# Attention with a mixture-of-experts branch: value products two at a visit, and an earlier negation of row maxima

## Chip, core and metric

The kernel runs on one core of one Trainium2 chip. The metric is the device time of one execution in microseconds (us), and lower is better.

## What is computed

The input x is 4 x 1024 tokens of 128 channels in float32. It is layer-normalised, and the result goes to two branches that are added to x.

```python
xn = _layernorm(x)
x = x + attention(xn) + experts(xn)

# attention: 16 heads of 8 channels
q, k, v = proj(Wq, bq), proj(Wk, bk), proj(Wv, bv)
attn = q @ k.T / sqrt(8) + alibi          # alibi depends on the key position
p = softmax(where(causal, attn, min))
out = (p @ v) @ Wo + bo

# experts: the best 2 of 8 for each token, weighted by a softmax over the two
h = silu(x @ Wg[e]) * (x @ Wu[e]);  y = h @ Wd[e] / sqrt(12)
```

## The kernel before, in words

Attention is done in 16 groups (G), each of one batch row and 4 heads. Queries and keys are split into three bf16 parts that are stacked along the contraction, so that one bf16 matmul gives a float32 score. A group is worked through twice.

**The maxima pass.** TensorE forms score chunks with queries on the partitions (`chunk`, L1400), and VectorE reduces each over the keys to a row maximum (`read_chunk`, L1159 where a causal bias is added, L1164 elsewhere). The maxima are transposed by TensorE (`transpose_maxima`, L1411), negated by ScalarE (`negate_maxima`, L856), split into three bf16 parts by GpSimd (`split_maxima`, L692 to L699) and put by three DMAs on SyncE's queue into three rows of the query operand (`place_maxima`, L513). So the second pass gets scores with the maximum already subtracted.

**The probability pass.** TensorE forms scores with keys on the partitions (`scores`, L1429, three PSUM banks in rotation), ScalarE takes the exponential into SBUF (`exponentials`, L888), GpSimd zeroes the upper triangle of diagonal tiles (L744), and TensorE multiplies by the values (`products`, L1447). The values of one head, with a column of ones for the denominator, are 32 columns wide. The four heads of a group go to four column tiles of the array and accumulate in one PSUM bank (bank 6). ScalarE copies this bank out at the end of each query half (`take_out`, L879).

**Units and turns.** Either pass has 12 units. In the probability pass, units 0 to 3 are the key tiles of the first query half (512, 384, 256 and 128 query columns), units 4 to 7 the full tiles of the second half (512 columns each), and units 8 to 11 its diagonal tiles (512, 384, 256, 128). A unit takes one to four PSUM fills, by its width. That makes 38 fills a group in both passes (FILLS). TensorE's program is a loop over these 38 turns i: in turn i of group g it issues chunk i of group g + 1, then score fill i + 3 of group g (AHEAD is 3), then whatever value products stand at this turn. The constant `PRODUCTS_AT` has for each unit the turn of its products (38 and more is the next group's turn less 38). I call the value products of one turn a visit.

**What holds the order.** A chunk, a maxima transpose and some rarer work share four PSUM banks in rotation (TURN_BANKS). The turn order is chunk 0, chunk 1, the second half's transpose (after turn 1), chunks 2 to 18, the first half's transpose for the next group (after turn 18), chunks 19 to 37. An entry waits until the entry four places before it has been read. So chunk 5 waits for the negation of the second half's maxima, the transpose after turn 18 waits for the read of chunk 15, chunk 19 for that of chunk 16, chunk 20 for chunk 17, chunk 21 for chunk 18, chunk 22 for the negation, and chunk 23 for chunk 19. Score fill j waits for exponential j - 3. Probabilities have four buffers, so the first exponential of unit u waits for the products of unit u - 4. The products of unit 0 also wait until ScalarE has copied out the second half of the group before (`take_out`, after the exponential 5). GpSimd's order in a group is: zero unit 0 (it waits for exponential 3), split the second half's maxima, zero unit 1, and so on. Score fill 11, the first of the second half, waits for the three DMAs of these maxima.

After the groups, 71 tiles of routed tokens go through the expert matrices, three matmul stages a tile.

Of the kernel before, what the change touches and what calls it, by code (L numbers as in the profile page):

```python
# [125 lines left out]

PRODUCTS_AT = (5, 7, 10, 14, 18, 23, 27, 31, 37, 37, 37, 40)
LATE_MAXIMA, EARLY_MAXIMA = 1, 18  # L130


# [89 lines left out]
def build(nc, x, Wq, bq, Wk, bk, Wv, bv, Wo, bo, Wr, Wg, Wu, Wd, out):  # L222
# [10 lines left out]
    with ctx:  # L233
# [544 lines left out]
        def _(act):  # L778
# [72 lines left out]
            def negate_maxima(g, hf):  # L851

                act.wait_ge(s_chunk, filled("maxima", g, hf))
                if g:
                    act.wait_ge(s_mt, 2 * g + hf - 1)
                nc.scalar.mul(negated[hf][:, :], ps[0:HG * QT, bank_of("maxima", g, hf), 0:P], -1.0  # L856
                              ).then_inc(s_negated, 1)
# [16 lines left out]
            def take_out(g, hf):  # L874

                act.wait_ge(s_pv, g * UNITS + (4 if hf == 0 else UNITS))
                if g:
                    act.wait_ge(s_taken[hf], g * TAKEN)
                nc.scalar.copy(ot[hf][:, :], ps[:, 6, :]).then_inc(s_ocopy, 1)  # L879

            def exponentials(g, j):

                u, h, heads = SCORES[j]
                n = HALF - prob_unit(u)[2]
                if h == 0 and (g or u >= PROBS):
                    act.wait_ge(s_pv, g * UNITS + u - PROBS + 1)
                act.wait_ge(s_score, g * FILLS + j + 1)
                nc.scalar.activation(prob[u % PROBS][:, h:h + heads, 0:n],  # L888
                                     ps[:, score_bank(g, j), 0:heads * n].rearrange("p (c t) -> p c t", c=heads),
                                     ACT.Exp).then_inc(s_exp, 1)  # L890

            for g in range(G):
                for j in range(FILLS):
                    exponentials(g, j)
                    if (g, j) == (COUNT_GROUP, COUNT_AT):
                        act.wait_ge(s_gap, 1)
                        nc.scalar.activation(rs[:, 4, :], rs[:, 3, :], ACT.Exp).then_inc(s_gap_exp, 1)
                    if j == 4:
                        negate_maxima(g, 1)
                    if j == 5 and g:  # L900
                        take_out(g - 1, 1)
                    if j == 18:
                        take_out(g, 0)
                    if j == 21 and g + 1 < G:
                        negate_maxima(g + 1, 0)
# [398 lines left out]
        def _(pe):  # L1304
# [129 lines left out]
            def products(g, u):  # L1434


                hf, kt, q0, diagonal = prob_unit(u)
                if diagonal:
                    pe.wait_ge(s_causal, g * 8 + (u + 1 if u < 4 else u - 3))
                else:  # L1440
                    pe.wait_ge(s_exp, exps_of(g, u))
                if u == 0:
                    pe.wait_ge(s_vcopy, g + 1)
                if u == 4 or u == 0 and g:
                    pe.wait_ge(s_ocopy, g * 2 + (u == 4))
                for h in range(HG):
                    last = nc.tensor.matmul(ps[32 * h:32 * h + 32, 6, q0:HALF], vs[g % 2][:, kt, h, :],  # L1447
                                            prob[u % PROBS][:, h, 0:HALF - q0],

                                            start=(kt == 0),  # L1450
                                            stop=(kt == (QT - 1 if hf == 0 else BT - 1)))
                last.then_inc(s_pv, 1)
# [38 lines left out]
            for g in range(G):  # L1491
                ahead = g + 1 < G
                for i in range(FILLS):
# [13 lines left out]
                    for u in range(UNITS):  # L1507
                        if PRODUCTS_AT[u] == i + FILLS and g:
                            products(g - 1, u)
                        if PRODUCTS_AT[u] == i:  # L1510
                            products(g, u)
# [3 lines left out]
            for u in range(UNITS):  # L1515
                if PRODUCTS_AT[u] >= FILLS:
                    products(G - 1, u)
# [68 lines left out]
```

## Time and profile before

| | |
|---|---|
| median of 3 runs | 709.75 us (708.32 to 710.8) |
| the profiled execution, its own time | 708.52 us |
| span from its first to its last instruction | 706.8 us |
| mean granted TensorE clock | 0.981 |
| TensorE matmul busy | 95% of the span |
| VectorE busy | 80% |
| ScalarE busy | 60% |
| GpSimd busy | 43% |

Busy time of TensorE is modelled, and its matmuls overlap: a 512-column matmul is shown as 0.38 us, while the next one starts 0.22 us after it. Distances between starts are therefore what to read. In the rows below, a timeline row that ends in xN merges N instructions of one form, and its duration runs from the first start to the last end. Engine names are PE for TensorE matmuls, PEld for its weight loads, DVE for VectorE, ACT for ScalarE, POOL for GpSimd and SPq for SyncE's queue. The value products are float32, and each is recorded as two instructions, so a unit of four heads is x8.

### The profile page before, as it was taken

The page shows a single profiled execution, that of the slowest core. Times are in us where ns is not written, and L with a number is a line of the kernel's source. Part 1 is how long each engine was busy: PE and PEld are TensorE (multiplying, and loading weights), DVE is VectorE, ACT ScalarE, POOL GpSimd, SP SyncE. Part 2 cuts the span into 40 slices and gives each one's busy share as a digit, 9 for nine tenths or more (in the row PEclk, how much of TensorE's full clock was granted, in tenths as well). Part 3 has the DMA queues.
Part 4 walks back from the last instruction along what each step waited for, and adds up shares of the span by engine and source line. Part 5 has one row for each costly group of instructions (what it writes and reads, how often), then busy time and mean ns, then how long its engine had stood idle before and what let it go on. Part 6 is the DMA issues. An engine that isn't in the chain of part 4 may idle for free.

```text
span 706.8 us, 17621 instructions
## 1 busy us (share of the span) xinstructions
PE 669.9 (95%) x5588; PEld 416.0 (59%) x5589; DVE 567.5 (80%) x1785; ACT 421.9 (60%) x877; POOL 307.4 (43%) x446
## 2 busy tenths in 40 slices
PE   8789999999999999999999999999999999999970
PEld 6565344344344344344344344346999999999960
DVE  7888999999998999999999999963766666666636
ACT  4546777777777777777777777786333333333320
POOL 2262563563233565565565564531333333333330
PEclk9899999999999999999999999999999999999995
DMA  9651663563644433455443345222522222222219
GB/s 209 184 160 48 141 142 87 185 138 89 199 114 119 130 119 104 128 154 138 124 121 100 115 118 133 91 96 48 116 47 48 54 46 49 50 51 49 48 39 349
DMA packets 115108, 79.14 MB, mean 112 GB/s; under 512 B 59696, under 2 KB 99120, under 8 KB 114912
## 3 DMA queue, kind: packets, MB, share of 16 engines
q1 hardware_dynamic: 108368, 65.00, 36.4%
q0 software_dynamic: 4608, 9.71, 4.2%
q10 hardware_dynamic: 2064, 3.58, 1.7%
q8 instruction: 36, 0.59, 0.4%
q14 instruction: 32, 0.26, 0.1%
HBM read 45.00 MB, written 32.84 MB: 110 GB/s over the span
## 4 chain that ended last, share of the span: by engine, by line
PE 79%; DVE 7%; DMA 4%; issue 3%; ACT 3%; POOL 3%; SPq 1%; POOLq 0%; DVEq 0%; ACTq 0%
PE ps L1538 18%; PE ps L1447 17%; PE ps L1400 17%; PE ps L1429 14%; PE ps L1548 9%; DVE junk L1159 2%; DMA qs<-mt 2%; DMA xn_all<-routed 2%; POOL prob_sb L744 1%; ACT prob_sb L888 1%; PE ps L1340 1%; PE ps L1461 1%; DVE mx L1164 1%; PE ps L1349 1%; DVE prob_sb L965 1%
## 5 line engine op out<-in xcount | busy, mean ns | idle before, releaser
L888 ACT ACTIVATE prob_sb<-ps 128x512 f32<-128x512 f32 (+1 forms) x608 | 306.2, 577 | 106.4 <-PE ps L1429 80.3
L1159 DVE CUSTOM_DVE_ANT_0 junk<-ps,causal_sb 128x256 bf16<-128x256 f32 (+3 forms) x512 | 219.9, 484 | 27.8 <-PE ps L1400 24.6
L1429 PE MATMUL ps<-qs,ks 103*128 103x128 bf16 (+4 forms) x1152 | 224.3, 273 | 2.3 <-DMA qs<-mt 1.4
L1400 PE MATMUL ps<-ks,qs 75*128 75x512 bf16 (+3 forms) x768 | 223.9, 329 | 1.3 <-ACT row_x L856 0.6
L1164 DVE TENSOR_REDUCE mx<-ps 128x1 f32<-128x512 f32 x256 | 158.6, 680 | 5.3 <-PE ps L1400 4.8
L1447 PE MATMUL ps<-prob_sb,vs 128*32 128x512 f32 (+3 forms) x1536 | 156.8, 496 | 0.1
L744 POOL TENSOR_SCALAR_AFFINE_SELECT prob_sb<-prob_sb 128x512 f32<-128x512 f32 x128 | 80.1, 638 | 174.7 <-ACT prob_sb L888 174.7
L1400 PEld LDWEIGHTS ps<-ks,qs 75*128 75x128 bf16 x768 | 70.3, 98 | 123.7 <-DVE mx L1164 44.5
L1429 PEld LDWEIGHTS ps<-qs,ks 78*128 78x128 bf16 (+1 forms) x1152 | 101.0, 98 | 64.3 <-ACT prob_sb L888 9.6
L1538 PE MATMUL ps<-row_out_all,qs 128*128 128x128 f32 x1136 | 138.4, 275 | 0.0
L1538 PEld LDWEIGHTS ps<-row_out_all,qs 128*128 128x128 f32 x1136 | 132.5, 192 | 0.2 <-issue 0.2
L771 POOL DMA_INDIRECT routed<-row_out_all,y_idx x71 | 68.7, 967 | 126.7 <-DVE y_idx L1278 103.5
L1267 DVE TENSOR_TENSOR prob_sb<-ps,prob_sb 128x512 f32<-128x512 f32 x71 | 49.1, 692 | 64.7 <-ACT prob_sb L913 46.8
L919 ACT ACTIVATE row_out_all<-ps,row_meta 128x128 f32<-128x128 f32 x71 | 26.1, 367 | 88.2 <-PE ps L1548 88.2
L1548 PE MATMUL ps<-weights,prob_sb 128*128 x568 | 75.1, 275 | 0.0
L724 POOL DMA_INDIRECT slots<-xn_all,slot_of x64 | 63.5, 993 | 16.0 <-issue 15.5
L1548 PEld LDWEIGHTS ps<-weights,prob_sb 128*128 128x128 f32 x568 | 69.1, 192 | 0.2 <-issue 0.2
L1447 PEld LDWEIGHTS ps<-prob_sb,vs 128*32 128x32 f32 x1536 | 33.6, 108 | 51.6 <-issue 28.3
L913 ACT ACTIVATE prob_sb<-ps 128x512 f32<-128x512 f32 x71 | 42.4, 597 | 35.7 <-PE ps L1538 35.7
L1197 DVE COPY qs<-weights 128x1024 f32 x71 | 49.1, 693 | 6.1 <-issue 1.9
L1206 DVE STREAM_TRANSPOSE row_out_all<-row_x 128x128 f32<-128x128 f32 x71 | 21.3, 301 | 0.0
L1159 DVE DVE_READ_ACCUMULATOR2_ANT mx<- 128x1 f32 x256 | 21.0, 82 | 0.0
(147 smaller groups left out, 389.8 us busy)
## 6 DMA issues: line engine op xcount, KB each, us to landing
qs<-q_split SPq DMA_DIRECT2D x96, 96.0 KB
ks<-k_split SPq DMA_DIRECT2D x96, 96.0 KB
results<-ot SPq DMA_DIRECT2D x32, 256.0 KB, 2.4
slots<-padrow SPq DMA_DIRECT2D x9, 520.0 KB, 7.8
row_x<-slots SPq DMA_DIRECT2D x144, 32.0 KB
q_split<-attn SPq DMA_DIRECT2D x10, 256.0 KB, 3.1
weights<-in_L_ffn_Wg SPq DMA_DIRECT2D x8, 256.0 KB, 3.0
weights<-in_L_ffn_Wu SPq DMA_DIRECT2D x8, 256.0 KB, 3.5
```

Of the source, the lines that this page charges most:

```text
L724: pool.indirect_dma_start(slots[:, :], bass.IndirectOffsetOnAxis(ap=slot_of[:, n, r:r + 1], axis=0), xn[:, n, :], None).then_inc(s_scatter ...
L744: nc.gpsimd.affine_select(out=first, in_=first, compare_op=ALU.is_ge, fill=0.0, base=0, pattern=[[0, HG], [1, P]], channel_multiplier=-1). ...
L771: pool.indirect_dma_start(routed[:, :], bass.IndirectOffsetOnAxis(ap=y_idx[s % 4][:, :], axis=0), y_out[s % 2][:, :], None).then_inc(s_rou ...
L888: nc.scalar.activation(prob[u % PROBS][:, h:h + heads, 0:n], ps[:, score_bank(g, j), 0:heads * n].rearrange("p (c t) -> p c t", c=heads), ...
L1159: ins = nc.vector.tensor_tensor_reduce(out=junk[bank][:, k * n:(k + 1) * n], in0=src, in1=causal_sb[:, HALF - n:HALF], scale=1.0, scalar=N ...
L1164: ins = nc.vector.tensor_reduce(dst[:, at:at + 1], src, AX.X, ALU.max)
L1197: nc.vector.tensor_copy(wgu[s % 2][:, :].rearrange("p (w x) -> p w x", w=2), both[:, :, bass.ds(e * HID, HID)]).then_inc(s_wgu, 1)
L1400: last = nc.tensor.matmul(ps[:, bank_of("chunk", g, i), k * n:(k + 1) * n], qs[g % 2][0:ROW_MAX, qt // QT, h + k, (qt % QT) * P:(qt % QT + ...
L1429: last = nc.tensor.matmul(ps[:, score_bank(g, j), k * n + lo - q0:k * n + hi - q0], ks[g % 2][0:rows, kt // QT, h + k, (kt % QT) * P:(kt % ...
L1447: last = nc.tensor.matmul(ps[32 * h:32 * h + 32, 6, q0:HALF], vs[g % 2][:, kt, h, :], prob[u % PROBS][:, h, 0:HALF - q0],  start=(kt == 0) ...
L1538: last = nc.tensor.matmul(ps[:, 2 * w + s % 2, j * P:(j + 1) * P], wgu[s % 2][:, at:at + P], row_t[s % 2][:, :], start=True, stop=True)
L1548: last = nc.tensor.matmul(ps[:, 6 + s % 2, 0:C], hid[s % 2][:, j * P:(j + 1) * P], wd_sb[:, bass.ds(e * HID + j * C, C)], start=(j == 0), ...
```

## The change

Products of units 2 and 3 are both done in turn 14, those of 4 and 5 in turn 23, and those of 6 and 7 in turn 31. ScalarE negates the second half's maxima after exponential 2, where it did so after exponential 4.

```diff
-PRODUCTS_AT = (5, 7, 10, 14, 18, 23, 27, 31, 37, 37, 37, 40)
+PRODUCTS_AT = (5, 7, 14, 14, 23, 23, 31, 31, 37, 37, 37, 40)
...
                     if (g, j) == (COUNT_GROUP, COUNT_AT):
                         act.wait_ge(s_gap, 1)
                         nc.scalar.activation(rs[:, 4, :], rs[:, 3, :], ACT.Exp).then_inc(s_gap_exp, 1)
-                    if j == 4:
+                    if j == 2:
                         negate_maxima(g, 1)
                     if j == 5 and g:
                         take_out(g - 1, 1)
```

## Rows read from the trace of the kernel before

**Rows 1.** The page, busy time: us, share of the span, instructions.
```profile
PE 669.9 (95%) x5588; PEld 416.0 (59%) x5589; DVE 567.5 (80%) x1785; ACT 421.9 (60%) x877; POOL 307.4 (43%) x446
```

**Rows 2.** The waits, whole run: us in total, times, longest.
```profile
PEld ps L1411 <- DVE mx L1164: 6.1, 15, 0.6
...
PEld ps L1429 <- DMA qs<-mt: 3.2, 5, 0.9
```

**Rows 3.** Timeline of TensorE, end of group 8's turns and start of group 9's.
```profile
303.70 2.14 PE L1447 MATMUL ps<-prob_sb,vs 128*32 128x512 f32 x24
305.78 0.39 PE L1400 MATMUL ps<-ks,qs 75*128 75x512 bf16 x1
...
306.62 0.27 PE L1411 MATMUL ps<-ident,mx_all 128*16 128x128 f32 x1
...
308.79 1.06 PE L1447 MATMUL ps<-prob_sb,vs 128*32 128x512 f32 x8
...
311.46 0.39 PE L1400 MATMUL ps<-ks,qs 75*128 75x256 bf16 x2
```

**Rows 4.** The same timeline, turns 10 to 37 of group 9.
```profile
312.88 0.64 PE L1447 MATMUL ps<-prob_sb,vs 128*32 128x256 f32 x8
313.46 0.39 PE L1400 MATMUL ps<-ks,qs 75*128 75x512 bf16 x1
...
317.42 0.27 PE L1411 MATMUL ps<-ident,mx 128*16 128x128 f32 x1
...
318.62 0.39 PE L1400 MATMUL ps<-ks,qs 75*128 75x512 bf16 x1
...
320.59 0.38 PE L1429 MATMUL ps<-qs,ks 78*128 78x512 bf16 x1
320.90 1.06 PE L1447 MATMUL ps<-prob_sb,vs 128*32 128x512 f32 x8
321.90 0.39 PE L1400 MATMUL ps<-ks,qs 75*128 75x512 bf16 x1
...
325.94 0.33 PE L1400 MATMUL ps<-ks,qs 75*128 75x384 bf16 x1
...
327.37 0.34 PE L1400 MATMUL ps<-ks,qs 75*128 75x384 bf16 x1
...
329.99 2.14 PE L1447 MATMUL ps<-prob_sb,vs 128*32 128x512 f32 x24
```

**Rows 5.** Timeline of VectorE in group 9, with the idle time before and its releaser.
```profile
311.89 0.42 DVE L1159 CUSTOM_DVE_ANT_0 junk<-ps,causal_sb 128x256 bf16<-128x256 f32 x1 [0.58 <-PE ps L1400]
...
314.12 8.01 DVE L1164 TENSOR_REDUCE mx<-ps 128x1 f32<-128x512 f32 x13
322.33 1.89 DVE L1164 TENSOR_REDUCE mx<-ps 128x1 f32<-128x512 f32 x3 [0.20 <-PE ps L1400]
```

**Rows 6.** Timeline of ScalarE, exponentials 0 to 4 of group 9 and after.
```profile
304.83 2.57 ACT L888 ACTIVATE prob_sb<-ps 128x512 f32<-128x512 f32 x5 [1.83 <-PE ps L1447]
307.29 0.25 ACT L856 ACTIVATE row_x<-ps 16x128 f32<-16x128 f32 x1
...
307.82 0.56 ACT L879 COPY ot<-ps 128x512 f32<-128x512 f32 x1
```

**Rows 7.** The same timeline cut to exponential 3 alone.
```profile
306.43 0.60 ACT L888 ACTIVATE prob_sb<-ps 128x512 f32<-128x512 f32 x1
```

**Rows 8.** Timeline of GpSimd, unit 0 of group 9.
```profile
307.10 0.63 POOL L744 TENSOR_SCALAR_AFFINE_SELECT prob_sb<-prob_sb 128x512 f32<-128x512 f32 x1 [0.90 <-ACT prob_sb L888]
```

**Rows 9.** Timeline of SyncE's queue, the three DMAs of group 9's maxima.
```profile
307.99 2.04 SPq L513 DMA_DIRECT2D qs<-mt  x3
```

**Rows 10.** DMA issues, 307.5 to 312.5 us: KB each, us to landing.
```profile
qs<-mt SPq DMA_DIRECT2D x3, 4.0 KB, 1.8
```

**Rows 11.** One line's instructions, whole run: ns min/median/max, first and last start.
```profile
L1185 DVE TENSOR_TENSOR attn<-attn,padrow x12: 593/616/637, 236.6 to 456.7; 128x256 f32<-128x256 f32 x12
```

## The prediction

> **What bounds the kernel now.** I read the page first. TensorE is busy for 95% of the span and VectorE for 80% [rows 1]. That makes TensorE the bound over the run and hides where VectorE is. The waits come next. TensorE's weight load for the transpose of the first half's maxima waits for VectorE's reductions in 15 cases of 16, 0.4 us each [rows 2]. So after turn 18 of nearly every group the two engines run level, and a busy share does not tell that. The timelines of one plain group, the tenth (group 9), give the rest. From the visit at 303.70 to the same visit at 329.99 it lasts 26.29 us [rows 3, 4].
>
> **What a visit costs.** A visit of one 512-column unit lasts 1.00 us from its first matmul to the next chunk (320.90 to 321.90) [rows 4]. The visit of units 8, 9 and 10 has 1152 columns and lasts 2.08 us (303.70 to 305.78) [rows 3]. So 640 more columns cost 1.08 us: 512 columns cost 0.86 us, and 0.14 us is fixed. Ahead of the visit there is another gap: the last score starts at 320.59, its stream is 0.22 us, and the visit starts 0.09 us later [rows 4]. A visit dropped therefore saves 0.14 + 0.09 = 0.23 us of TensorE's time. The change drops three a group, 0.69 us, or 11 us over 16 groups, if TensorE alone sets the pace. The gaps stand where TensorE goes from full-width to 32-column matmuls and back. The Trainium skill, "TensorEngine Tiling (Array Packing)", Key Properties, has it that changing the tiling mode drains the engine. By that rule alone the change would gain those 11 us, which is the first rival below.
>
> **Units 2 and 3 in turn 14.** The visit at 312.88 with its gap takes 0.09 + 0.58 = 0.67 us before chunk 11 at 313.46 [rows 4]. Chunk 11 now starts at 312.79. After turn 14 the work is done and the rest is 0.23 us early. But the transpose after turn 18 needs the read of chunk 15. VectorE reads chunks 11 to 23 in one run of 13 that starts at 314.12 and lasts 8.01 us; three such reads last 1.89 us, so one more costs 0.61 us, and a single one takes 0.67 us [rows 5]. This run hangs on chunk 8 (VectorE waits 0.58 us for it and starts at 311.89) [rows 3, 5], which lies ahead of the change. The read of chunk 15 ends at 314.12 + 4 x 0.61 + 0.67 = 317.24, and the transpose runs at 317.42 with its weight load before [rows 4]. At most 0.1 us of the saving is left there. I take 0.05 us. The bounds are 0 and 0.23.
>
> **Units 4 and 5 in turn 23.** Before, unit 4's visit of 1.00 us stood right behind that transpose and let VectorE catch up (chunk 19 starts at 318.62) [rows 4]. Now chunk 19 could start at 317.5, but its bank is free when chunk 16 is read: 314.12 + 5 x 0.61 + 0.67 = 317.86. Chunk 20 waits for the read of 17, to 318.47, and chunk 21 for that of 18, to 319.08 [rows 5]. From then on TensorE keeps its own pace, 0.44 us a turn (four and a half turns from 318.62 to 320.59 are 1.97 us) [rows 4]. Chunk 22 starts at 319.52, chunk 23 at 319.96 and its score at 320.18. From this score to chunk 24 it was 1.31 us with one unit in the visit, and is 1.31 + 0.86 = 2.17 us with two. So chunk 24 starts at 322.35, with semaphores at 322.40, where it was 321.90: 0.5 us late in spite of a visit less. The time has gone into a TensorE wait for VectorE before the visit and a VectorE wait for TensorE behind it. VectorE already idled 0.20 us there [rows 5]. The bounds: 0.4 us if no wait costs anything beyond its reads, 0.6 us if each wait adds 0.06 us to the reads' pace.
>
> The same page of the Trainium skill, section PSUM Bottleneck, says that tiling speeds up TensorE but not the emptying of PSUM. The four turning banks are that case here: [rows 5] give reads at 0.61 us against turns of 0.44 us.
>
> **Units 6 and 7 in turn 31.** From chunk 24 to chunk 31 it was 4.04 us with unit 6's visit (0.09 + 1.00) in it, so 2.95 us without: chunk 31 starts at 325.35 (325.94 before). Its bank needs the read of chunk 27, which started 0.4 us behind chunk 24 plus three reads, and ends at 322.8 + 3 x 0.61 + 0.67 = 325.3: just in time. To chunk 32 it was 1.43 us, and is 1.43 + 0.86 = 2.29 us [rows 4]. So chunk 32 starts at 327.64, against 327.37. From there nothing differs. The three merges together make a plain group 0.3 us longer (0.2 to 0.4).
>
> **The negation behind exponential 2.** The transpose that it reads ends at 306.62 + 0.27 = 306.89 [rows 3]. Exponential 3 starts at 306.43 now [rows 7]. With the negation before it ScalarE stands idle from 306.4 to 306.9, needs some 0.15 us of issue for the negation, and begins exponential 3 at about 307.07, 0.64 us late. The copy of bank 6, at 307.82 for 0.56 us [rows 6], then ends at 309.02, as exponentials 4 and 5 run back to back before it. The products of unit 0 need that copy and start at 308.79 now [rows 3]. The copy ended at 308.38 before, so 0.41 us of the 0.64 are slack, and TensorE is 0.25 us late from there on. Nothing takes it back before chunk 8, on which VectorE's run hangs. The bounds are 0 (if exponentials 4 and 5 take up the delay, which needs gaps that the rows don't show) and 0.4 (if the visit begins 0.15 us behind the copy).
>
> What it was to bring, an earlier split, it doesn't: GpSimd's first work in the group is zeroing unit 0, and it waits for exponential 3 (0.90 us idle, start 307.10) [rows 8]. The negation at 307.29 is there before GpSimd is free. So the split and the three DMAs move later by the same 0.64 us. The last of these DMAs is issued near 309.5 [rows 9] and lands 1.8 us later [rows 10], near 311.3, now 311.95. Score fill 11 comes some 0.22 us behind chunk 8, at 311.7, now 311.95: level in a plain group. But TensorE's load already waits for these DMAs in five groups, 3.2 us in total [rows 2]. I take four of them to repeat the late landing, and there the delay is 0.64 us and not 0.25, so 0.4 us more each.
>
> **The sum.** A plain group: 0.3 + 0.25 = 0.55 us. There are 15 groups with chunks of a next group in them: 8.3 us. Late DMAs: 4 x 0.4 = 1.6 us. In three groups VectorE also does four operations of 0.62 us [rows 11] between turns 14 and 23. Two of them stand before the read of chunk 18, in the stretch in which VectorE now sets the pace, where a visit had covered part; I take 0.4 us each, 1.2 us (0 to 1.2 each). The last group has no chunks, and its merges save up to 0.69 us while ScalarE sets its pace: 0. Together +11 us. The expert stage is untouched. The profiled execution took 708.52 us, and 719.5 follows; the runs' median is 1.2 us above this execution, so 720.5 us.
>
> **The rivals.**
> - *The drains are all that counts.* TensorE saves 3 x 0.23 x 16 = 11 us and the waits for VectorE stay what they are. For it: TensorE's 95%, and no visible wait in the plain group's rows before turn 18. Against it: the 15 waits of rows 2, and the sums of VectorE's reads above. With the negation at nothing it gives 709.75 - 11 = 699 us, with its 0.25 us a group 702.5. It decides if the reads of chunks 16 to 18 were 0.8 us earlier than I have them. Chance 0.09.
> - *The merges cancel.* Savings and waits balance, as they would if chunk 19's wait were half as long, and only the negation costs, nothing or 0.25 us a group: 708 to 713 us. For it: the merge at turn 31 does give back 0.2 us of the 0.5. Chance 0.17.
> - *The waits compound.* The late split makes fill 11 wait in every group, 0.4 us more in the other 11: 725 us, and with 1.2 us in each of the three groups with extra VectorE work 728. For it: the landing is level in the plain group. Chance 0.10.
> - *My forecast*, 0.64, from 714 to 725.
>
> **The numbers.** The range for 8 in 10 goes from 711 to 725 us: my forecast and the upper part of the second rival. About 0.3% (2 us) is what a measurement of this kernel can tell from no change. Faster than that: 0.09 from the first rival and 0.01 from the second. Within it: 0.08, from the second. Slower: 0.82.
>
> **What the changed kernel's profile would show.** Three visits fewer a group, x16 rows of about 1.95 us in turns 23 and 31 (0.86 x 2 and the modelled tail). TensorE's weight loads at L1400 waiting for L1164 more than before, in chunks 19 to 21, and VectorE's L1164 idle near 0.7 us behind turn 23. ScalarE's L856 with an idle time before it that is put down to L1411, 16 times near 0.5 us. The copy at L879 and the visit of unit 0 later against exponential 0 by 0.6 and 0.25 us. The distance of two x24 visits at 26.8 us in a plain group. If chunk 24 follows the transpose by less than before (4.48 us, 317.42 to 321.90), the walk through VectorE's reads was wrong and the first rival is right; if L856 has no idle time before it, the negation's term falls.

## The result, and the profile after

The changed kernel takes 723.46 us (median of 4 runs, 720.73 to 724.73) against 710.27 us for the kernel before (4 runs, 708.32 to 711.59). The ratio is 1.0183, 95% interval 1.0144 to 1.0221: 13 us slower. The forecast was 720.5 us, with 711 to 725 as the range.

The first look is at the page: busy time, and the chain that ended last by engine. The first fence is of the kernel before, whose chain was not shown yet, the second of the changed one.

```profile
PE 79%; DVE 7%; DMA 4%; issue 3%; ACT 3%; POOL 3%; SPq 1%; POOLq 0%; DVEq 0%; ACTq 0%
```

```profile
PE 673.5 (93%) x5588; PEld 417.2 (58%) x5589; DVE 567.3 (79%) x1785; ACT 417.6 (58%) x877; POOL 307.5 (43%) x446
...
PE 64%; DVE 17%; DMA 5%; ACT 5%; issue 4%; POOL 3%; SPq 1%; POOLq 0%; ACTq 0%; DVEq 0%
```

The busy shares hardly moved [rows 1]. The chain did: VectorE's part of it went from 7% to 17%, and TensorE's from 79% to 64%. The same work is done, but more of the end now hangs on VectorE.

The timeline of TensorE in group 9 of the changed kernel answers to rows 3 and 4. Exponential 0 of this group starts at 311.94, where it was 304.83, so 7.11 us are to be taken off for a comparison.

```profile
310.81 2.14 PE L1447 MATMUL ps<-prob_sb,vs 128*32 128x512 f32 x24
...
313.73 0.27 PE L1411 MATMUL ps<-ident,mx_all 128*16 128x128 f32 x1
...
316.13 1.07 PE L1447 MATMUL ps<-prob_sb,vs 128*32 128x512 f32 x8
...
318.80 0.39 PE L1400 MATMUL ps<-ks,qs 75*128 75x256 bf16 x2
...
324.69 0.27 PE L1411 MATMUL ps<-ident,mx 128*16 128x128 f32 x1
325.19 0.39 PE L1400 MATMUL ps<-ks,qs 75*128 75x512 bf16 x1 [0.23 <-DVE mx L1164]
...
325.79 0.39 PE L1400 MATMUL ps<-ks,qs 75*128 75x512 bf16 x1
...
326.39 0.39 PE L1400 MATMUL ps<-ks,qs 75*128 75x512 bf16 x1
...
327.80 1.92 PE L1447 MATMUL ps<-prob_sb,vs 128*32 128x512 f32 x16
329.66 0.39 PE L1400 MATMUL ps<-ks,qs 75*128 75x512 bf16 x1
...
335.00 0.34 PE L1400 MATMUL ps<-ks,qs 75*128 75x384 bf16 x1
...
337.62 2.14 PE L1447 MATMUL ps<-prob_sb,vs 128*32 128x512 f32 x24
```

From x24 visit to x24 visit this plain group lasts 26.81 us, and it was 26.29 [rows 3, 4]. Chunks 19, 20 and 21 (325.19, 325.79, 326.39) come 0.60 us apart, the pace of VectorE's reads, and only the next ones return to 0.44 us. The wait in brackets, 0.23 us, is short beside the real gap, as the modelled busy time of the matmul ahead covers the rest. Starts are to be compared, not idle times.

VectorE in the same group, with the idle time before:

```profile
319.23 0.42 DVE L1159 CUSTOM_DVE_ANT_0 junk<-ps,causal_sb 128x256 bf16<-128x256 f32 x1 [0.58 <-PE ps L1400]
...
321.46 7.86 DVE L1164 TENSOR_REDUCE mx<-ps 128x1 f32<-128x512 f32 x13
330.08 1.89 DVE L1164 TENSOR_REDUCE mx<-ps 128x1 f32<-128x512 f32 x3 [0.76 <-PE ps L1400]
```

The run of 13 reads is still there, without a gap, and behind it VectorE waits 0.76 us for chunk 24, where it waited 0.20 [rows 5]. First TensorE waits for VectorE, then VectorE for TensorE.

ScalarE at the start of the group, GpSimd's first work, and the DMAs of the maxima (rows 6 to 9 before):

```profile
311.94 1.57 ACT L888 ACTIVATE prob_sb<-ps 128x512 f32<-128x512 f32 x3 [1.83 <-PE ps L1447]
314.03 0.27 ACT L856 ACTIVATE row_x<-ps 16x128 f32<-16x128 f32 x1 [0.52 <-PE ps L1411]
...
315.43 0.56 ACT L879 COPY ot<-ps 128x512 f32<-128x512 f32 x1
```

```profile
314.85 0.63 POOL L744 TENSOR_SCALAR_AFFINE_SELECT prob_sb<-prob_sb 128x512 f32<-128x512 f32 x1 [1.55 <-ACT prob_sb L888]
```

```profile
315.75 2.03 SPq L513 DMA_DIRECT2D qs<-mt  x3
```

ScalarE stands idle 0.52 us before the negation, for the transpose. GpSimd's first work and the first DMA come 2.91 and 3.81 us behind exponential 0, where they came 2.27 and 3.16 us behind it: the negation that was moved earlier made both 0.65 us later.

One thing in the trace was in no forecast. In group 10 one visit takes nearly twice its time. First the timeline of TensorE, and then the busy time by stretch (us, busy us and instructions of TensorE, weight loads, VectorE, ScalarE, GpSimd, granted clock, DMA share, GB/s). The last fence is the kernel before, in the stretch that lies equally far behind exponential 0 of its group 10.

```profile
355.19 0.39 PE L1400 MATMUL ps<-ks,qs 75*128 75x512 bf16 x1 [0.53 <-DVE mx L1164]
...
356.60 3.61 PE L1447 MATMUL ps<-prob_sb,vs 128*32 128x512 f32 x16
```

```profile
352.00:356.00 4.00, 2.85 (x12) 0.79 (x11) 4.00 (x8) 3.31 (x8) 2.18 (x5) 1.00 0.06 18
356.00:360.20 4.20, 4.20 (x21) 0.76 (x19) 3.21 (x6) 1.41 (x3) 0.03 (x1) 0.59 0.45 145
360.20:364.00 3.80, 3.80 (x32) 1.92 (x32) 3.42 (x8) 3.14 (x8) 0.85 (x2) 1.00 0.29 72
```

```profile
344.40:348.40 4.00, 3.82 (x24) 1.20 (x27) 4.00 (x8) 3.35 (x8) 1.92 (x5) 1.00 0.06 18
```

TensorE was busy for 2.85 of 4 us (3.82 in the kernel before), as it waited for VectorE, which had two divisions among its reads and was busy all the time. Then the granted clock was at its lower level, 1.2 GHz, for most of the next stretch, and the two-unit visit took 3.61 us, where it takes 1.92. Group 10 lasted 30.49 us. Group 14, with the same extra work and no such stretch, lasted 28.97 us. Two kernels below let the price be checked in the same way: a stretch of 3.4 us made group 14 1.5 us longer than group 10, and one of 6.8 us made it 3.0 us longer.

**Where the time went.** Taken from exponential 0 of one group to that of the next, groups 0 to 14 last 413.5 us, against 400.5. That is 13.0 us more: 3.1 us in the six plain groups (0.52 each), 4.1 us in groups 0 to 5, and 5.7 us in groups 6, 10 and 14, which have the divisions. Two more pieces of the difference between the two traces are not the change's: all before exponential 0 of group 0 is 1.05 us longer (in the profiles of the kernels below this time runs from 63.4 to 66.6 us), and the rest behind group 14 is 0.7 us longer.

### The profile page after: what moved, and what is told of

The parts are those of the page before. It is cut to its first block, busy times and chain, and to the rows that moved or that the text cites. A ratio compares the mean times of both kernels' runs of the same rounds, so it can differ in the third digit from the quotient of the medians.

```text
span 721.4 us, 17621 instructions
## 1 busy us (share of the span) xinstructions
PE 673.5 (93%) x5588; PEld 417.2 (58%) x5589; DVE 567.3 (79%) x1785; ACT 417.6 (58%) x877; POOL 307.5 (43%) x446
## 4 chain that ended last, share of the span: by engine, by line
PE 64%; DVE 17%; DMA 5%; ACT 5%; issue 4%; POOL 3%; SPq 1%; POOLq 0%; ACTq 0%; DVEq 0%
PE ps L1538 18%; PE ps L1447 14%; PE ps L1400 11%; PE ps L1429 9%; PE ps L1548 9%; DVE mx L1164 9%; DVE junk L1159 5%; ACT prob_sb L888 3%; DMA qs<-mt 2%; DMA xn_all<-routed 2%; POOL prob_sb L744 1%; DMA weights<-in_L_attn_x 1%; PE ps L1340 1%; PE ps L1461 1%; PE ps L1349 1%
## 5 line engine op out<-in xcount | busy, mean ns | idle before, releaser
L888 ACT ACTIVATE prob_sb<-ps 128x512 f32<-128x512 f32 (+1 forms) x608 | 300.6, 579 | 116.8 <-PE ps L1429 92.1
L1447 PE MATMUL ps<-prob_sb,vs 128*32 128x512 f32 (+3 forms) x1536 | 148.6, 497 | 2.2 <-ACT ot L879 0.9
L1429 PEld LDWEIGHTS ps<-qs,ks 78*128 78x128 bf16 (+1 forms) x1152 | 96.0, 98 | 72.4 <-ACT prob_sb L888 21.8
L1447 PEld LDWEIGHTS ps<-prob_sb,vs 128*32 128x32 f32 x1536 | 39.1, 109 | 65.4 <-issue 37.2
L724 POOL DMA_INDIRECT slots<-xn_all,slot_of x64 | 62.9, 982 | 15.9 <-issue 15.5
L1159 DVE DVE_READ_ACCUMULATOR2_ANT mx_late<- 128x1 f32 x256 | 21.4, 84 | 0.0
```

Source lines behind the costliest of these rows:

```text
L724: pool.indirect_dma_start(slots[:, :], bass.IndirectOffsetOnAxis(ap=slot_of[:, n, r:r + 1], axis=0), xn[:, n, :], None).then_inc(s_scatter ...
L888: nc.scalar.activation(prob[u % PROBS][:, h:h + heads, 0:n], ps[:, score_bank(g, j), 0:heads * n].rearrange("p (c t) -> p c t", c=heads), ...
L1159: ins = nc.vector.tensor_tensor_reduce(out=junk[bank][:, k * n:(k + 1) * n], in0=src, in1=causal_sb[:, HALF - n:HALF], scale=1.0, scalar=N ...
L1429: last = nc.tensor.matmul(ps[:, score_bank(g, j), k * n + lo - q0:k * n + hi - q0], ks[g % 2][0:rows, kt // QT, h + k, (kt % QT) * P:(kt % ...
```

## The experiments

Each kernel was timed against the kernel before on the same chip. A period is the time from exponential 0 of one group to that of the next in the profile; "plain" is that of groups 7, 11 and 13, 26.28 to 26.29 us before.

### The two edits apart

**Merged visits only**

```diff
-PRODUCTS_AT = (5, 7, 10, 14, 18, 23, 27, 31, 37, 37, 37, 40)
+PRODUCTS_AT = (5, 7, 14, 14, 23, 23, 31, 31, 37, 37, 37, 40)
```

> The three merged visits, with the negation left behind exponential 4. Theory A (VectorE's reads hold chunks 19 to 21, and the two-unit visit in turn 23 cannot be covered by four banks): a plain group lasts 26.6 us, 0.3 more than before, and the whole 5 to 8 us more than before. Theory B (only the negation costs, the merges save their drains): 11 us less than before. Theory C (merges and waits cancel): within 2 us of before.

Measured: 719.71 us, ratio 1.0163 (1.0143 to 1.0184). TensorE's visits of units 8 to 10 at the ends of a plain group:

```profile
308.00 2.14 PE L1447 MATMUL ps<-prob_sb,vs 128*32 128x512 f32 x24
...
334.62 2.14 PE L1447 MATMUL ps<-prob_sb,vs 128*32 128x512 f32 x24
```

This group (9) lasts 26.62 us, groups 7, 11 and 13 last 26.57, so 0.28 us more than before. The whole is 11 us slower, more than the 5 to 8 us expected. Some of that is the clock: group 14 lasts 31.48 us, with the clock at its lower level for 6.8 us of it, and group 10, with the same work and none of it, 28.51 us. Groups 0 to 14 take 10.3 us more than before, and with 3.0 us for the clock taken off 7.4 are left, within what was expected. Theories B and C fall.

**Negation only**

```diff
-                    if j == 4:
+                    if j == 2:
                         negate_maxima(g, 1)
```

> Visits as before, the negation behind exponential 2. Theory A: ScalarE stands idle 0.3 to 0.5 us before the negation in each group, the copy of bank 6 is 0.5 to 0.6 us late, the visit of unit 0 some 0.2 us, so a plain group lasts 26.5 us; with late DMAs in four groups 4 to 6 us more than before. Theory B (ScalarE has the time): within 1 us of before.

Measured: 715.40 us, ratio 1.0093 (1.0056 to 1.0130), so 6.6 us more, where 4 to 6 were expected. ScalarE and the two visits around group 9:

```profile
312.02 0.27 ACT L856 ACTIVATE row_x<-ps 16x128 f32<-16x128 f32 x1 [0.52 <-PE ps L1411]
```

```profile
308.80 2.14 PE L1447 MATMUL ps<-prob_sb,vs 128*32 128x512 f32 x24
335.32 2.14 PE L1447 MATMUL ps<-prob_sb,vs 128*32 128x512 f32 x24
```

The plain group lasts 26.52 us, 0.23 more, and groups 0 to 14 take 4.6 us more. In a plain group the two parts add up: 0.28 + 0.23 is the 0.52 us of the changed kernel within a hundredth. The timed differences don't, 10.9 and 6.6 us against 13.2. In the profiles groups 0 to 14 take 10.3 and 4.6 us more against 13.0, which is 2.0 us apart, and without the stretches at the lower clock (an estimate, 1.5 us for each 3.4 us of them) 7.4 and 4.6 us against 11.5. The rest of the timed gap is open; the interval of this kernel alone runs from 4 to 9 us.

**Negation behind exponential 3**

```diff
-                    if j == 4:
+                    if j == 3:
                         negate_maxima(g, 1)
```

> Visits as before, the negation behind exponential 3, one earlier than before. Theory A (the cost of the earlier negation is ScalarE's wait for the transpose that ends 0.45 us behind the start of exponential 3): no wait, so a plain group of 26.3 us and within 1 us of before in all. Theory F (any negation ahead of exponential 4 delays what follows): 2 to 4 us more than before.

Measured: 708.66 us, ratio 1.0003 (0.9967 to 1.0039), and a plain group of 26.28 to 26.29 us. In the trace the negation follows exponential 3 with no idle time before it:

```profile
304.14 2.19 ACT L888 ACTIVATE prob_sb<-ps 128x512 f32<-128x512 f32 x4 [1.83 <-PE ps L1447]
306.24 0.27 ACT L856 ACTIVATE row_x<-ps 16x128 f32<-16x128 f32 x1
```

So an earlier negation is free down to the place at which its transpose is ready, 2.1 us behind exponential 0, and behind exponential 2, where ScalarE waits 0.52 us, it costs 0.23 us in every plain group. It gains nothing either: GpSimd still takes its first unit first.

### Which merge

**Units 4 and 5 only**

```diff
-PRODUCTS_AT = (5, 7, 10, 14, 18, 23, 27, 31, 37, 37, 37, 40)
+PRODUCTS_AT = (5, 7, 10, 14, 23, 23, 27, 31, 37, 37, 37, 40)
```

> Only units 4 and 5 are merged, in turn 23; negation behind exponential 4. Theory A: this merge alone carries the loss of the merges, 0.4 to 0.5 us a plain group, 7 to 10 us more than before, as the visit right behind the transpose after turn 18 is gone and chunks 19 to 21 wait for VectorE. Theory B: one drain less, 0.23 us a group, 3.5 us less than before.

Measured: 718.77 us, ratio 1.0179 (1.0126 to 1.0233), and 26.70 us a plain group, 0.41 more than before. VectorE's reads:

```profile
317.28 7.86 DVE L1164 TENSOR_REDUCE mx<-ps 128x1 f32<-128x512 f32 x13
325.90 1.89 DVE L1164 TENSOR_REDUCE mx<-ps 128x1 f32<-128x512 f32 x3 [0.76 <-PE ps L1400]
```

This merge has the whole mark of the changed kernel, the 0.76 us in which VectorE waits for chunk 24. Over groups 0 to 14 it costs 9.0 us. Of these some 1.5 us are the clock's: group 14 has a stretch of 3.4 us at the lower level and lasts 29.64 us, group 10 has none and lasts 28.15. Theory B, one drain saved, falls.

**The other two merges**

```diff
-PRODUCTS_AT = (5, 7, 10, 14, 18, 23, 27, 31, 37, 37, 37, 40)
+PRODUCTS_AT = (5, 7, 14, 14, 18, 23, 31, 31, 37, 37, 37, 40)
```

> Units 2 and 3 in turn 14 and units 6 and 7 in turn 31, units 4 and 5 apart in turns 18 and 23; negation behind exponential 4. Theory A: the merge of 2 and 3 gives 0 to 0.1 us a group (the transpose after turn 18 waits for the read of chunk 15), that of 6 and 7 0.1 to 0.2 us: 2 to 4 us less than before. Theory B: two drains less, 7 us less than before.

Measured: 710.73 us, ratio 1.0032 (1.0009 to 1.0055). The whole missed the 2 to 4 us less that were expected, though the plain group did what it should: 26.08 us.

```profile
303.54 2.14 PE L1447 MATMUL ps<-prob_sb,vs 128*32 128x512 f32 x24
...
329.62 2.14 PE L1447 MATMUL ps<-prob_sb,vs 128*32 128x512 f32 x24
```

The gain is lost where VectorE has its divisions. Groups 6, 10 and 14 last 28.07, 28.19 and 28.53 us, against 27.49, 27.40 and 27.26. In group 10 there is a wait of TensorE for the reads ahead of turn 31, which the kernel before does not have:

```profile
351.09 0.39 PE L1400 MATMUL ps<-ks,qs 75*128 75x512 bf16 x1 [0.34 <-DVE mx L1164]
```

And behind group 14 there is a stretch of 6.8 us at the lower clock; all that follows exponential 0 of group 15 is 2.8 us longer than before. Groups 0 to 14 together take 1.2 us more than before: a merge that pays in a plain group pays back in one with more work on VectorE.

### Is it VectorE's reads, and what stands behind them

**Short reads, visits as before.** The maxima of the undiagonal chunks are taken over half of their keys.

```diff
-                        ins = nc.vector.tensor_reduce(dst[:, at:at + 1], src, AX.X, ALU.max)
+                        ins = nc.vector.tensor_reduce(dst[:, at:at + 1], src[:, 0:n // 2], AX.X, ALU.max)
```

> Leaves out half of the keys of the undiagonal chunks in the maxima: VectorE's reads at L1164 take 256 of 512 columns (some 0.35 us each and not 0.61). Visits as before. Theory A (TensorE sets a plain group's 26.3 us before the change): the plain group stays at 26.2 to 26.3 us, and only the groups in which VectorE has other work get shorter, some 3 us over the whole. Theory B (VectorE was the bound already): 1 us less in every group, 15 us in all.

Measured: 706.12 us, ratio 0.9951 (0.9919 to 0.9984). One such read now takes 0.42 us:

```profile
L1164 DVE TENSOR_REDUCE mx<-ps x256: 394/424/437, 44.4 to 454.1; 128x1 f32<-128x256 f32 x128
```

A plain group stays at 26.29 us. VectorE was not the bound of the kernel before in such a group; it was just level with TensorE. Groups 6, 10 and 14 get 0.4 to 0.8 us shorter.

**Short reads, merged visits.** The same edit on the three merges.

> The same short reads with the three merged visits, negation behind exponential 4. Theory A (VectorE's reads took the merges' saving, and nothing else is near): a plain group of 25.6 us, 0.7 us under the short-read kernel without merges, 10 us in all. Theory A2 (behind VectorE stands ScalarE, whose exponentials of 0.5 us each have only three banks of cover for a visit of 1.9 us): the loss of 0.3 us a group is gone but little is gained, 26.1 to 26.3 us a plain group.

Measured: 708.02 us, ratio 0.9988 (0.9967 to 1.0009), and 26.33 us a plain group, no gain and nearly no loss. That is A2. The waits in 27 us of the two traces, about one plain group, show who took VectorE's place, first with the visits as before, then with the merges:

```profile
PEld ps L1429 <- ACT prob_sb L888: 0.2, 1, 0.2
```

```profile
PEld ps L1429 <- ACT prob_sb L888: 3.0, 10, 0.4
```

With the merged visits the weight loads of TensorE's scores wait ten times in that window for an exponential to empty one of their three banks, where they waited once.

**Short reads and short exponentials.** Units 4 to 7 also have only half of their query columns exponentiated, from the second group on.

```diff
+                w = n // 2 if g and PROBS <= u < 2 * PROBS else n
-                nc.scalar.activation(prob[u % PROBS][:, h:h + heads, 0:n],
-                                     ps[:, score_bank(g, j), 0:heads * n].rearrange("p (c t) -> p c t", c=heads),
+                nc.scalar.activation(prob[u % PROBS][:, h:h + heads, 0:w],
+                                     ps[:, score_bank(g, j), 0:heads * n].rearrange("p (c t) -> p c t", c=heads)[:, :, 0:w],
                                      ACT.Exp).then_inc(s_exp, 1)
```

> Leaves out half of the keys in those maxima and, from the second group on, half of the query columns in the exponentials of units 4 to 7 (256 of 512). Visits as before. All theories: TensorE alone sets a plain group, 26.2 to 26.3 us.

Measured: 705.11 us, ratio 0.9955 (0.9928 to 0.9982), a plain group of 26.28 us:

```profile
301.78 2.14 PE L1448 MATMUL ps<-prob_sb,vs 128*32 128x512 f32 x24
328.06 2.14 PE L1448 MATMUL ps<-prob_sb,vs 128*32 128x512 f32 x24
```

**The same with the three merges.**

> The same short reads and short exponentials with the three merged visits, negation behind exponential 4. Theories A and A2: now the merges keep what the dropped gaps between full-width and 32-column matmuls give, 0.6 to 0.7 us a plain group, 8 to 11 us under the same kernel without merges. Theory D (a dropped visit saves nothing on TensorE itself): no difference to that kernel.

Measured: 699.81 us, ratio 0.9864 (0.9826 to 0.9903), and 25.84 us a plain group (group 11 here):

```profile
352.07 2.14 PE L1448 MATMUL ps<-prob_sb,vs 128*32 128x512 f32 x24
377.91 2.14 PE L1448 MATMUL ps<-prob_sb,vs 128*32 128x512 f32 x24
```

With both readers of PSUM out of the way the merges save 0.44 us a plain group and 5.3 us in all (group 9, whose exponential 11 comes 0.47 us later in this trace, gains nothing). Theory D falls: a dropped visit is worth something. But it is less than the 0.6 to 0.7 us and 8 to 11 us that were expected. The 0.25 us that are missing in a plain group were not traced to their place; the diagonal chunks and their exponentials were left at full length.

### Where the visits should stand

**Seven visits, placed by the reads**

```diff
-PRODUCTS_AT = (5, 7, 10, 14, 18, 23, 27, 31, 37, 37, 37, 40)
+PRODUCTS_AT = (7, 7, 11, 11, 18, 24, 24, 30, 30, 37, 37, 40)
```

> Seven visits a group, as in the changed kernel, but placed by VectorE's reads: units 0 and 1 in turn 7, 2 and 3 in turn 11, 4 alone in turn 18 behind the transpose, 5 and 6 in turn 24, 7 and 8 in turn 30, 9 and 10 in turn 37, 11 in turn 2 of the next group; negation behind exponential 4. Theory A (the place of the visits decides, not their number): a plain group of 25.6 to 25.8 us, 6 to 9 us less than before in all. Theory E (any two-unit visit of 512 columns starves the four banks): no gain, a plain group of 26.3 to 26.6 us.

Measured: 726.07 us, ratio 1.0213 (1.0141 to 1.0285): 17 us more, where 6 to 9 us less were expected. The plain groups 7, 8, 11 and 12 last 25.73 to 25.75 us, as expected of them, and 9 and 13 last 26.38. All is lost in groups 0 to 5, which take 15.5 us more than before, and in group 10, 4.8 more; group 6 is 0.6 shorter. Groups 0 to 5, in which VectorE also routes the tokens, last 27.6 to 32.5 us, and group 10 lasts 32.2. Group 0, TensorE's timeline, and the stretches around it:

```profile
74.36 0.40 PE L1400 MATMUL ps<-ks,qs 75*128 75x128 bf16 x4 [2.42 <-DVE mx L1159]
```

```profile
65.00:74.00 9.00, 6.62 (x54) 2.98 (x52) 8.96 (x24) 5.94 (x14) 6.92 (x11) 1.00 0.38 94
74.00:76.00 2.00, 1.64 (x19) 0.75 (x23) 2.00 (x9) 0.99 (x2) 1.92 (x2) 0.96 1.23 219
76.00:86.00 10.00, 9.63 (x37) 2.37 (x30) 7.64 (x22) 4.86 (x10) 2.33 (x5) 0.50 0.19 35
```

VectorE is busy for 8.96 of 9 us while TensorE waits, and then the granted clock is at its lower level for 10 us. There is a second stretch of 10 us in group 10, behind 10 us in which TensorE was busy for 8.37, and one of 3.4 us in group 2. The theory of the plain group held, and the number of the whole was made without the groups in which VectorE has other work.

**The same placement in six plain groups only**

```diff
+BALANCED_AT = (7, 7, 11, 11, 18, 24, 24, 30, 30, 37, 37, 40)
+BALANCED = (7, 8, 9, 11, 12, 13)
+def products_at(g):
+    return BALANCED_AT if g in BALANCED else PRODUCTS_AT
...
-                        if PRODUCTS_AT[u] == i + FILLS and g:
+                        if g and products_at(g - 1)[u] == i + FILLS:
-                        if PRODUCTS_AT[u] == i:
+                        if products_at(g)[u] == i:
```

> The placement by VectorE's reads (0 and 1 in turn 7, 2 and 3 in turn 11, 4 in turn 18, 5 and 6 in turn 24, 7 and 8 in turn 30) only in the six groups without other work between VectorE's reads of turns 2 to 25 (groups 7, 8, 9, 11, 12, 13); all other groups and the negation as before. Theory A: groups 7 and 11 last 25.7 us, 8 and 12 25.7 us, 9 and 13 26.4 us, and with the other groups unchanged the whole is 2 to 3 us less than before. Theory G (the half clock comes wherever visits are merged): no gain, or more than before.

Measured over five rounds: 706.02 us against 708.81, ratio 0.9960 (0.9933 to 0.9988). This beats both kernels. Groups 7 to 9 together last 77.07 us (79.17 before), 11 to 13 last 77.05 (79.17). Groups 6, 10 and 14 last 0.2, 0.8 and 0.8 us longer, but the last two only by the mark that a period is counted from: with unit 8 in turn 30 exponential 0 of the next group no longer waits for it, and so comes 0.8 us earlier in its group. That makes group 7 24.95 us and not 25.7, and group 10, which starts at the early mark and ends at the late one, 0.8 us too long. Counted from the transpose after turn 1 instead, groups 7 to 9 last 25.73, 26.38 and 25.73 us (26.28, 26.60 and 26.29 before), group 10 27.41 (27.40) and group 14 26.86 (26.82). So 1.33 us are saved in either run of three groups, and only groups 2 and 6 give back some, 0.3 and 0.2 us. Theory G falls.

**The changed kernel with VectorE's divisions late**

```diff
-DIVIDED_AT = (14, 17, 20, 23)
+DIVIDED_AT = (24, 27, 30, 33)
```

> The changed kernel, with the four divisions that VectorE does in groups 6, 10 and 14 moved from turns 14, 17, 20 and 23 to turns 24, 27, 30 and 33. Theory A (these divisions lie in the stretch in which VectorE sets the pace, and TensorE's long waits there come ahead of the half clock): groups 6, 10 and 14 last 27.5 to 28.2 us, no half clock between groups 1 and 15, and the whole is 3 to 5 us less than the changed kernel, 1.1 to 1.4% over before. Theory H (the divisions' place makes no difference): as the changed kernel, 1.8% over before.

Measured: 721.32 us, ratio 1.0171 (1.0121 to 1.0221), not the 1.1 to 1.4% that theory A gave. By run times this doesn't tell A from H: the changed kernel stood at 1.0183, and the intervals overlap. The profile does for its own execution. Groups 6, 10 and 14 last 27.68, 27.96 and 28.00 us, where they were 28.38, 30.49 and 28.97, while groups 7 and 11 last 0.35 us longer. Groups 0 to 14 take 3.6 us less in sum. There is no stretch at the lower clock between groups 1 and 14, but one of 3.4 us at the start of group 15, and 1.9 of the 3.6 us are given back behind exponential 0 of that group. So the place of the divisions matters in the three groups, but the clock's stretch moved and did not go away.

## Why the forecast held, and where it was off

Group 9 of the changed kernel is set against the walk through the rows, with 7.11 us taken off for the group's later start, and the 0.23 us that the negation puts ahead of chunk 8 as well from there on.

- *Units 2 and 3.* The transpose after turn 18 was to keep 0.05 us of the 0.23 us saved. It stands at 324.69 - 7.34 = 317.35, 0.07 us earlier than before. Right.
- *Units 4 and 5.* Chunks 19, 20 and 21 were put at 317.86, 318.47 and 319.08. They are at 317.85, 318.45 and 319.05. Chunk 24 was put at 322.35 to 322.40, and is at 322.32. VectorE's idle time behind it was put near 0.7 us, and is 0.76. The merge alone costs 0.41 us a plain group.
- *Units 6 and 7.* Chunk 32 was put at 327.64, and is at 327.66. The three merges cost 0.28 us a plain group (0.3 forecast).
- *The negation.* Exponential 3 was to start at 307.07: 314.21 - 7.11 = 307.10. ScalarE's wait is 0.52 us, in 14 groups of 16. The copy of bank 6 was put 0.64 us late and is 0.50 late, as the negation's old slot between exponentials 4 and 5 is empty now. But the visit of unit 0 begins 0.14 us behind the copy, which I had only as a bound. The two cancel: 0.23 us (0.25 forecast).
- *The three groups with divisions and the late DMAs.* This is the term that was too small. For each of them it was 0.4 us for the late DMA and 0.4 for the divisions on top of 0.55, so 1.35 us a group. Groups 6, 10 and 14 take 0.89, 3.09 and 1.71 us more. Exponential 11, whose score fill waits for the DMAs, divides this in two. Up to it they take 0.04, 0.72 and 0.84 us more, where 0.65 each was forecast: the late landing, which group 6 doesn't have. Behind it they take 0.85, 2.37 and 0.87 us more, where 0.7 each was forecast. So the two terms were near, and the 1.5 us that group 10 takes beyond them is the stretch at the lower clock. No part of my sum had the clock in it: the kernel before has it at full speed through all the groups, and I didn't ask what longer waits of TensorE would do to it.
- *Groups 0 to 5.* They were counted as plain but for one late DMA, 3.7 us. They take 4.1 us.
- *The rivals.* That the drains alone count fell with the merges alone, 1.6% slower. That merges and waits cancel fell with the same run. The fill that waits in every group did not come: exponential 11 is 0.24 us later against exponential 0 in plain groups, as chunk 8 is.

Group 14's weight load for the score fill ahead of exponential 11, before and changed:

```profile
444.98 0.10 PEld L1429 LDWEIGHTS ps<-qs,ks 78*128 78x128 bf16 x1 [0.55 <-DMA qs<-mt]
```

```profile
458.13 0.10 PEld L1429 LDWEIGHTS ps<-qs,ks 78*128 78x128 bf16 x1 [1.17 <-DMA qs<-mt]
```

The mechanism held in the plain groups, but for the two errors around the copy of bank 6 that cancel. The groups with more VectorE work took 5.7 us where 4.1 were forecast, and nearly all of that difference is the clock, which the forecast left out. With 4.1 us in groups 0 to 5 and 3.1 in the plain ones this makes the 13.0 us, against 11 forecast. The two timed medians are 13.2 us apart. The terms of the forecast's sum make 11.1 us, and 720.8 us with the median of 709.75; the 720.5 us are rounded down.

That the range held has some luck in it. The clock's stretches differ from kernel to kernel in length and place (6.8 us of them with the merges alone, 3.4 us in the changed kernel, none in the attention groups with the negation alone), and nothing in the forecast bounded them.

The Trainium skill, "TensorEngine Tiling (Array Packing)", Key Properties, says that changing the tiling mode drains the array. The kernels with short reads and short exponentials are in line with it: three visits fewer save 0.44 us a plain group, 0.15 us a visit, where the gaps in the rows gave 0.23. The same page of the Trainium skill, section PSUM Bottleneck, says that tiling speeds up TensorE and not the emptying of PSUM. Here it decided the outcome, and VectorE was not the only reader: with its reads at 0.42 us, ScalarE's exponentials held the merges at 26.33 us.

## What to carry to other kernels

A short interruption of the busiest engine can be the time in which another catches up, so before work is merged into one long visit, walk the turns between the visits against the reader of each bank: here four banks of 0.61 us reads and three of 0.5 us exponentials could not carry nine turns of 0.44 us and then a visit of 1.9 us. Check the schedule in the groups that carry extra work too, since seven visits that gained 0.55 us in a plain group cost 17 us in the whole. Count groups from a mark that the change doesn't move. And an operation moved ahead of its input makes its engine wait for it, with all that stands behind.

## What the hardware showed that was not expected

- TensorE's clock came down inside the attention groups in the profiles of six kernels, all with merged visits and VectorE's reads at full length: 3.4 us at the lower level in group 10 of the changed kernel, behind 4 us in which it was busy for 2.85; some 10 us in group 0 with the seven placed visits, behind a wait of 2.42 us. Not every stretch follows a wait for VectorE: with the other two merges the clock fell in group 15, in which VectorE has no maxima to read, behind 8.8 us in which TensorE was busy for 7.68, and the kernel before was busy for 8.28 of 9 us there and kept its clock. In the profile of the kernel before it stayed at full speed through all 16 groups. These are single executions, and what makes the clock fall was not isolated. That such stretches make the spread of the changed kernel's runs (720.73 to 724.73 us, mean granted clock 0.981 to 0.976) was only argued; runs without a trace show the mean alone.
- A read of 256 columns takes VectorE 0.42 us (median) and one of 512 0.68 us, so half of the columns is not half of the time.
